# Attention layers of a hybrid stack: all key tiles of a group's value matmuls in one burst, in the first two steps of each layer

### What does this kernel compute?

```python
# self-attention (B=32, 256 queries, 256 keys, 16 heads of width 8)
scores = jnp.einsum('bhqd,bhkd->bhqk', q, k) * scale
attn = jax.nn.softmax(scores, axis=-1)
out = jnp.einsum('bhqk,bhkd->bhqd', attn, v)
...
# cross-attention (512 keys, the same for all 32 sequences)
score = jnp.einsum('bhsd,bhtd->bhst', qh, kh) / jnp.sqrt(jnp.float32(DH))
attn = jax.nn.softmax(score, axis=-1)
a = jnp.einsum('bhst,bhtd->bhsd', attn, vh)
```

### What was edited?

In the steps up to the second sequence of each attention layer (s below base + 2), every key tile's value matmuls are issued together, at the last but one of the former places: (1, 0) for self-attention, (2, 1) for cross-attention. All later steps keep the former places. No matmul is added or removed.

```diff
-    VALUES_AT = {x: t for t, x in enumerate(at["values"])}
+    VALUES_AT = {x: (t,) for t, x in enumerate(at["values"])}
+    ONE_BURST = {at["values"][-2]: tuple(range(KT))}
+    bursts = lambda s: ONE_BURST if isinstance(s, int) and s < base + 2 else VALUES_AT
...
-                    t = VALUES_AT.get((h % GH, m))
-                    if t is not None and h < GH and live(s - 1):
-                        values(s - 1, (par + 3) % 4, NGR - 1, t)
-                    if t is not None and h >= GH and live(s):
-                        values(s, par, h // GH - 1, t)
+                    for t in bursts(s).get((h % GH, m), ()):
+                        if h < GH and live(s - 1):
+                            values(s - 1, (par + 3) % 4, NGR - 1, t)
+                        if h >= GH and live(s):
+                            values(s, par, h // GH - 1, t)
```

### What does the profiler show before the change?

How to read it: one execution, slowest core, us unless ns; L and a number is a source line. 1 busy time by engine, 2 the same in 40 slices (tenths; PEclk the granted TensorE clock), 3 DMA queues, 4 the chain that set the end, 5 groups by cost and what they waited for, 6 DMA issues and landing times.

```text
span 4192.1 us, 96960 instructions
## 1 busy us (share of the span) xinstructions
PE 3895.3 (93%) x28144; PEld 2470.7 (59%) x28144; DVE 3153.1 (75%) x9080; ACT 2438.0 (58%) x5737; POOL 1180.5 (28%) x2485
## 2 busy tenths in 40 slices
PE   6999999799997999998999799999759999999997
PEld 5777777577774655556777555555433444444435
DVE  4777777788876878857888688887656788888848
ACT  4666666355552666664555346666623677777775
POOL 2444334200004555420000144443341111111105
PEclk9999999899996999989999889999975899999999
DMA  4111111000004444420000054444011111111101
GB/s 133 42 50 50 50 49 43 1 0 0 0 0 89 95 86 91 92 49 1 0 0 0 19 102 97 95 95 90 2 35 25 27 31 33 33 33 33 28 8 40
DMA packets 119678, 183.46 MB, mean 44 GB/s; under 512 B 23796, under 2 KB 103068, under 8 KB 103452
## 3 DMA queue, kind: packets, MB, share of 16 engines
q1 hardware_dynamic: 115140, 178.13, 18.1%
q10 hardware_dynamic: 4288, 2.24, 0.2%
HBM read 141.64 MB, written 38.67 MB: 43 GB/s over the span
## 4 chain that ended last, share of the span: by engine, by line
PE 58%; DMA 10%; DVE 5%; issue 4%; POOL 3%; ACT 1%; SPq 1%; DVEq 0%; POOLq 0%; ACTq 0%
PE bank L1096 11%; PE bank L1081 9%; DMA bounce_m<-arena 7%; PE bank L1064 7%; PE bank L620 6%; PE bank L638 6%; PE bank L621 6%; PE bank L1067 3%; PE bank L628 3%; PE bank L1141 2%; DMA arena<-bounce_m 2%; PE bank L1160 1%; DVE arena L1261 1%; DMA bounce<-arena 1%; PE bank L1129 1%
## 5 line engine op out<-in xcount | busy, mean ns | idle before, releaser
L1191 ACT ACTIVATE arena<-bank 128x512 f32<-128x512 f32 x2048 | 1158.4, 596 | 663.0 <-PE bank L1081 636.2
L1263 DVE TENSOR_REDUCE arena<-bank 128x2 f32<-128x512 f32 x1024 | 683.0, 681 | 235.6 <-PE bank L1067 218.7
L1081 PE MATMUL bank<-arena 75*128 75x256 bf16 x4096 | 818.2, 283 | 37.4 <-DMA arena<-bounce_m 32.8
L1261 DVE TENSOR_REDUCE arena<-bank 128x1 f32<-128x512 f32 x1024 | 668.5, 687 | 203.3 <-PE bank L1064 194.6
L1096 PE MATMUL bank<-arena 128*32 128x256 f32 x8192 | 682.2, 406 | 3.3 <-ACT arena L1199 2.8
L685 ACT ACTIVATE arena<-bank,x_w 128x128 f32<-128x128 f32 x1152 | 339.1, 366 | 430.3 <-PE bank L621 428.5
L193 POOL TENSOR_TENSOR ln_rstd<-ln_var,neg_half 128x2 f32<-128x2 f32 x256 | 178.7, 698 | 1452.1 <-DVE ln_var L188 1450.9
L1081 PEld LDWEIGHTS bank<-arena 75*128 75x128 bf16 x4096 | 398.4, 101 | 262.5 <-issue 48.3
L1064 PE MATMUL bank<-arena 72*128 72x512 bf16 x1024 | 425.3, 418 | 24.7 <-DMA arena<-bounce 21.6
L1067 PE MATMUL bank<-arena 72*128 72x256 bf16 x2048 | 417.3, 290 | 33.1 <-DMA arena<-bounce 24.1
L716 DVE SCALAR_TENSOR_TENSOR arena<-bank,x_w,arena 128x128 f32<-128x128 f32 x1152 | 333.6, 346 | 51.0 <-DVE arena L711 41.4
(11 more groups left out here) (156 smaller groups left out, 6224.3 us busy)
## 6 DMA issues: line engine op xcount, KB each, us to landing
arena<-bounce SPq DMA_DIRECT2D x288, 192.0 KB
arena<-bounce SPq DMA_DIRECT2D x576, 64.0 KB
arena<-bounce_f SPq DMA_DIRECT2D x32, 1024.0 KB, 4.6
bounce<-arena SPq DMA_DIRECT2D x160, 192.0 KB, 2.1
x_res<-L_attn_a_x SPq DMA_DIRECT2D x4, 1024.0 KB, 9.6
out<-x_res SPq DMA_DIRECT2D x32, 128.0 KB, 1.7
bounce_m<-arena SPq DMA_DIRECT2D x96, 24.0 KB, 7.5
arena<-bounce_m SPq DMA_DIRECT2D x96, 24.0 KB
```

The source lines that it names most:

```text
L1081: x = nc.tensor.matmul(bank[ST + (h * UH + m) % 2][:, t * T:(t + 1) * T], kk, qs[0:STACK + M_ROWS, u4, h, :], start=True, stop=True)
L1191: nc.scalar.activation(weights[:, w0:w0 + 2, :].rearrange("p t q -> p (t q)"), bank[ST + (h * UH + m) % 2][:, :], ACT.Exp).then_inc(exp_do ...
L1261: o = nc.vector.tensor_reduce(e.a_max[:, u, h * J + m:h * J + m + 1], src[:, :], X, ALU.max)
L1263: o = nc.vector.tensor_reduce(e.a_max[:, u, h * J:(h + 1) * J], src[:, :].rearrange("p (t k) -> p t k", k=T), X, ALU.max)
```

### How fast was the old version?

| | before |
|---|---|
| time, median of 3 | 4179.01 us (4161.66 to 4201.68) |
| profiled execution, its own time | 4193.97 us |
| its span in the trace | 4192.1 us |
| mean granted TensorE clock | 0.939 |
| TensorE matmul busy | 3895.3 us, 93% |
| VectorE busy | 3153.1 us, 75% |
| ScalarE busy | 2438.0 us, 58% |
| value matmuls (L1096), busy | 682.2 us, 8192 instructions |
| share of the ending chain on TensorE | 58% |

### What was expected?

The prediction took TensorE's low granted clock early in the cross layer as the limit. From the profiled 4194 us it took 42 us for the earlier rise and some 6 us directly: 4146 us, range 4130 to 4188.

### What happened to the run time?

The kernel now needs 1.2% less time.

The changed kernel takes 4130.78 us, median of 4 (4127.64 to 4145.63), against 4178.69 us before, median of 4 (4161.66 to 4201.68): 48 us less. The ratio is 0.9883, 95% interval 0.984 to 0.9926. The forecast was 4146 us, with a gain within 1% as the likeliest outcome. The earlier rise of the clock, which it named, made the gain; the size was put at 33 us.

What follows compares the result with a forecast made beforehand.

Steps and rivals of the forecast that it cites:

- The granted clock is the real limit in the first steps: Cross layer's early windows: TensorE busy 8.00 of 8 us, but clock 0.50 until about 3290; late rise costs 46 us.
- The clock will rise within one or two groups of heads: Cross layer: with joined value bursts the clock rises near 3190, instead of after more than two steps.
- 100 us more at the high clock are worth 42 us: Cross layer: about 100 us run at the high clock, gaining 100 x (1 - 42/73) = 42 us.
- The reason given: longer stretches without breaks, and the value work as one stretch: Cross layer: stream between value bursts grows from two to four units to eight; value work becomes one 4 us stretch.
- Fewer breaks in the stream, the short losses ahead of each value burst, save some 6 us directly: Cross and self layers: 40 bursts removed at 0.16 to 0.3 us, 6 to 12 us, partly taken back by VectorE's reductions.
- the saving was reduced from 48 to 33 us for the median execution: Whole kernel: the rise seems to fall differently in each execution, so against the 4179 median the gain is 33 us, 0.8%.
- The slow case, in which the bursts do not lift the clock: Self layers' clock too stays at 0.50 through their first two steps: 4215 us; slower by over 1% given 0.08.

### Why was the prediction right about the earlier rise of the clock and short on the size?

**The main cause.** The change gains because TensorE's clock rises earlier in the cross-attention layer. In the profiles three of the layer's first steps took 46.8, 49.0 and 32.8 us with the old order and 27.6, 27.0 and 27.2 with the new, and the layer shrank from 949.5 to 901.7 us, 47.8 us, where the medians of the whole kernel differ by 48. That it is the clock and not the order of the values is shown by a kernel with every value matmul at its old place and sixteen bf16 matmuls added in the layer's first step that use all 128 rows (partitions of their inputs): the layer took 902.4 us and the kernel 4149.84 us against 4188.14. With the same sixteen on 72 rows the clock stayed at 0.50 for another 126 us, the layer took 960.6 us, and the kernel 4179.27 against 4183.69.

In the table, the middle column is the time from the layer's first score matmul to the rise of the clock. Each row is one profiled execution, or as many as it says.

| kernel | clock rises after, us | cross layer, us |
|---|---|---|
| before | 161 | 949.5 |
| old order there, burst in the self layers only (its slowest execution) | 220 | 975.7 |
| old order, 72-row matmuls added | 178 | 960.6 |
| old order, 128-row bf16 matmuls added | 46, in the added stretch | 902.4 |
| old order, 128-row 4-byte matmuls added | 46, in the added stretch | 902.1 |
| burst in the cross layer only (two profiles) | 57, 58, first burst | 901.6, 902.0 |
| full change (three profiles) | 57, 56, 58, first burst | 901.7, 901.0, 902.0 |

The later the rise, the longer the layer: 104 us more at the low clock go with 47.8 us, and 163 us more with 74.0, about 0.46 us for each in both.

Point by point:

- **The granted clock is the real limit in the first steps.** Right. In the profile before, TensorE was busy 8.00 of 8 us for more than 100 us of the cross layer at 0.50 (1.2 GHz). The Trainium skill, TensorE: Matmul & The Clock Gate, section "What's actually happening", has the low clock as the default state from which activity releases the engine, and speaks of how busy it has been. The runs here agree that work releases it. They differ on busy, and the measurement decides: 16 back-to-back matmuls with 72 of 128 rows, on an engine without a pause, did not release it; the same with 128 rows did.
- **The clock will rise within one or two groups of heads.** Right. It rose with the first joined burst, 57.2 us after the layer's first score matmul; before it took 161.3. That is 104 us less low clock, against 100 forecast.
- **100 us more at the high clock are worth 42 us.** Somewhat too low. The forecast took the rate from instructions counted in two windows, 42 against 73. By whole steps, 49.0 us at the low clock and 27.2 at the high one, 104 us are worth 104 x (1 - 27.2/49.0) = 46 us; the layer shrank by 47.8.
- **The reason given: longer stretches without breaks, and the value work as one stretch.** The first half fails. Adding 128-row matmuls lifted the clock with every break of the old order in place, and 7 us of 72-row matmuls without a break did not. The second half stands: the burst is 3.39 us of matmuls that use all 128 rows, while the score matmuls around it use 72 and 75. A slip on the way: with the old places the stream between bursts was one, one, two and four units long, not two to four.
- **Fewer breaks in the stream, the short losses ahead of each value burst, save some 6 us directly.** Too high. Once the clock is up, a step with joined bursts takes 27.0 us (two marks that both lie at the high clock) and a later one without takes 27.2. That is 0.2 us a step, and since the clock rose with the first joined burst, the other breaks in the cross layer were removed at the high clock. The breaks removed are 21 and 14, not 24 and 16, as each layer has seven joined bursts. The 14 in the self layers showed no gain: with the burst in those layers only, the kernel took 4192.89 us against 4188.14, with an interval too wide to show 2 us. So the 42 and the 6 us were too low and too high by about as much, and that their sum of 48 met the layer's 47.8 is in part luck.
- **The step that failed: the saving was reduced from 48 to 33 us for the median execution.** The forecast took the profiled execution at 4194 us, subtracted 48, and compared 4146 with the median of 4179. That holds only if the 15 us by which this execution lay above the median were a rise of the clock in the cross layer later than usual, and no second trace stood behind it. The runs showed something else. Of three profiles with a late rise this one has the shortest cross layer, 949.5 us against 960.6 (7 us of it added work) and 975.7. Its lateness lay elsewhere, at least in the rotary layer: 608.8 us, where six profiles with the old order in that layer range from 583.1 to 608.8 and four with the new order from 588.9 to 610.8. Such differences come and go with either order: the two self layers together took 1147.6 to 1193.9 us in the six and 1147.6 to 1204.8 in the four. The clock goes with them: over the last 48 us of the rotary layer its mean was 0.65 before and 0.93 in the changed kernel. The changed kernel's profiled execution stood 15 us lower in the two self layers (588.9 + 568.0 against 608.8 + 563.0), which is the distance from 4146 to 4131. Between medians the gain of the full change was 48, 57 and 55 us in three sets of runs, not 33. And 48 of 4179 is 1.15%, so the likeliest outcome, a gain within 1%, missed for the same reason.
- **The slow case, in which the bursts do not lift the clock**, did not occur: in all five profiles with the burst in the cross layer the clock rose during the first one or at its end.

**The full change against its parts.** On one chip the full change took 4166.46 us and the burst in the cross layer alone 4168.83, with 4221.95 before. What the order in the two self-attention layers adds is not distinguishable from nothing.

**Left open.** Why the clock rises only after two to four steps with the old order, at a moment that differs between profiles (161 to 220 us after the layer's first score matmul), was not traced. Each kernel was profiled in one execution of a set, so where the clock rises in a median execution is not shown. The gain of the whole kernel is less sure than that of the layer: kernels whose cross layer took 901 to 902.4 us gained 31 to 57 us in their medians. The change does nothing about the other falls of the clock.

### What carries over to other kernels?

Look at the granted clock beside the busy time in the windows at the start of each stage: a TensorE that is always busy can still be at 0.50, where a step took 49.0 us here against 27.2. If most of the work uses part of the rows, as here (72 and 75 of 128), try to put the work that uses all of them into one stretch at the start of the stage, or even to add a few microseconds of it: sixteen useless matmuls made this kernel 38 us faster in the median. When an effect is subtracted from one profiled execution, compare its other stages with those of another execution first, and compare full change and part on one chip.

### What did the runs show of the hardware that was not expected?

- The clock stayed at 0.50 for over 100 us of unbroken TensorE work with 72 and 75 rows, mixed with 4-byte value bursts of 1.02 us and a few other short matmuls on 128 rows; in the changed kernel the clock rose with one burst of 3.39 us.
- Format made no difference in this test: added bf16 and 4-byte matmuls on 128 rows both lifted the clock within their stretch, and the layer took 902.4 and 902.1 us.
- The medians of the unchanged kernel were 4179, 4188, 4184 and 4222 us in four sets of runs, while the cross layer with the early rise took 901.0 to 902.4 us in seven profiles. With a late rise it took 949.5 to 975.7 in three profiles, so the moment of one rise moves an execution by 48 to 74 us, more than the 43 us between these medians. Whether it is what sets them apart is not shown.
